# Moving delta matmuls, SiLU, input blocks and LayerNorm statistics to other units of a fused Mamba and MoE loop

**Profile.** The page is one execution under the profiler, slowest core; times in us unless marked ns, Lnnn a source line. Parts: engine busy times, 40 slices in busy tenths (PEclk is TensorE's granted clock), DMA queues, the critical chain, the costliest instruction groups (busy, mean ns, idle before and its releaser), DMA issues.

```text
span 4618.6 us, 54757 instructions
## 1 busy us (share of the span) xinstructions
PE 3859.4 (84%) x13450; PEld 1909.7 (41%) x13450; DVE 3776.3 (82%) x4143; ACT 3095.4 (67%) x4810; POOL 3482.4 (75%) x1644
## 2 busy tenths in 40 slices
PE   4888887888888888888888888887888888888877
PEld 2344443433434343444434344343434434343444
DVE  5898988989888888989889898888889888898810
ACT  4677767677677766767676676777667676766733
POOL 3788787878778787887879787787878878787800
PEclk8989898888889888889889888898888889898889
DMA  5444453544445354444535344453544445354411
GB/s 125 112 121 110 109 134 99 134 106 125 104 113 133 102 130 108 122 111 108 134 97 138 104 123 105 114 133 102 128 107 125 109 110 133 98 136 106 120 39 52
DMA packets 210634, 521.90 MB, mean 113 GB/s; under 512 B 45914, under 2 KB 73186, under 8 KB 210116
## 3 DMA queue, kind: packets, MB, share of 16 engines
q1 hardware_dynamic: 210244, 517.63, 44.2%
HBM read 235.26 MB, written 11.67 MB: 53 GB/s over the span
## 4 chain that ended last, share of the span: by engine, by line
PE 40%; DVE 20%; issue 17%; ACT 12%; POOL 4%; SPq 4%; DMA 2%; DVEq 1%; ACTq 0%; POOLq 0%
PE bank L466 13%; PE bank L475 13%; DVE ring L845 11%; PE ybank L441 4%; SPq L1161 4%; POOL ring L1053 3%; PE bank L487 3%; PE bank L413 2%; DVE bank L807 2%; ACT g L689 2%; DVE acc L873 2%; DVE ring L828 2%; PE bank L430 2%; DVE bank L818 1%; PE bank L451 1%
## 5 line engine op out<-in xcount | busy, mean ns | idle before, releaser
L1053 POOL TENSOR_TENSOR ring<-ring,BC 128x1024 f32<-128x1024 f32 x1024 | 2216.4, 2180 | 787.0 <-DVE ring L845 786.7
L845 DVE TENSOR_TENSOR_SCAN ring<-dA,h,ring 128x512 f32<-128x512 f32 x2048 | 2479.1, 1265 | 330.4 <-ACT dA L679 310.4
L679 ACT ACTIVATE dA<-rep,Asc 128x512 f32<-128x512 f32 x2051 | 1366.0, 685 | 799.7 <-DVE ring L845 757.0
L466 PE MATMUL bank<-tT,w1b 128*128 128x512 f32 x2208 | 1159.1, 670 | 210.4 <-ACT g L689 88.4
L475 PE MATMUL bank<-w2b,g 128*128 128x256 f32 x4288 | 1142.2, 427 | 161.2 <-ACT g L694 70.8
L1041 POOL TENSOR_TENSOR ring<-rep,BC 128x2048 f32<-128x2048 f32 x257 | 1164.3, 4531 | 86.6 <-DMA rep<-dd 56.2
L475 PEld LDWEIGHTS bank<-w2b,g 128*128 128x128 f32 x4288 | 910.8, 217 | 495.5 <-issue 304.4
L466 PEld LDWEIGHTS bank<-tT,w1b 128*128 128x128 f32 x2208 | 442.8, 212 | 896.4 <-issue 736.2
L441 PE MATMUL ybank<-ring,sel 128*32 128x512 f32 x4096 | 639.1, 662 | 149.7 <-DVE zs L854 111.4
L828 DVE TENSOR_TENSOR ring<-rep,bank 128x2048 f32<-128x2048 f32 x257 | 582.0, 2264 | 26.5 <-DMA rep<-dd 21.3
L689 ACT ACTIVATE g<-bank,b 128x512 f32<-128x512 f32 x536 | 355.0, 683 | 295.3 <-PE bank L466 292.6
(11 more groups left out here) (117 smaller groups left out, 2354.4 us busy)
## 6 DMA issues: line engine op xcount, KB each, us to landing
rep<-dd SPq DMA_DIRECT2D x2064, 128.0 KB, 2.3
w1b<-in_w SPq DMA_DIRECT2D x138, 512.0 KB, 3.5
w2b<-in_w SPq DMA_DIRECT2D x138, 512.0 KB, 3.5
BC<-bc_rows SPq DMA_DIRECT2D x268, 256.0 KB, 7.3
xln<-in_x SPq DMA_DIRECT2D x18, 512.0 KB, 5.5
out<-acc SPq DMA_DIRECT2D x18, 512.0 KB, 4.3
x<-in_x SPq DMA_DIRECT2D x17, 512.0 KB, 6.4
bc_rows<-dbl SPq DMA_DIRECT2D x17, 128.0 KB, 2.3
```

What stands on the lines that cost most here:

```text
L466: ins = pe.matmul(ps[:, :], w1b[:, k, tok(hb)], tT[:, k, :], start=(k == 0), stop=(k == KD - 1))
L679: act.activation(dA[DA_BANK[i]][:, :], rep[:, un // UG % 2, jj, 0, :], ACT.Exp, scale=Asc[:, a:a + 1]).then_inc(dA_done, 1)
L845: dve.tensor_tensor_scan(s, dA[DA_BANK[i]][:, :], s, h[:, k, i:i + 1], ALU.mult, ALU.add).then_inc(scan_done, 1)
L1053: pool.tensor_tensor(products(pu, 2 * half, 2), states(pu, 2 * half, 2), row, ALU.mult).then_inc(hc_done, 1)
```

**Old kernel.**

| | before |
|---|---|
| time, median of 3 | 4627.38 us (4619.75 to 4628.57) |
| profiled execution, time | 4620.44 us |
| its span | 4618.6 us |
| TensorE (PE) busy | 3859.4 us, 84% |
| VectorE (DVE) busy | 3776.3 us, 82% |
| GpSimd (POOL) busy | 3482.4 us, 75% |
| ScalarE (ACT) busy | 3095.4 us, 67% |
| mean granted TensorE clock | 0.89 |
| chain that ended last, by engine | PE 40%, DVE 20%, issue 17%, ACT 12%, POOL 4%, SPq 4%, DMA 2% |

**Reference program.**

```python
# layer 1: bidirectional-difference Mamba, on LayerNorm(x)
xz = einsum('bld,ed->bel', LN(x), in_proj_w);  x, z = split(xz)
x = silu(causal_conv1d(x, conv_w, conv_b))                 # 512 channels, 4 taps
for r in (1, 2):                                            # two branches
    dt, B, C = split(einsum('bdl,kd->bkl', x, xr_proj_w))   # 16, 16, 16 rows
    delta = softplus(dtr_proj_w @ dt + dtr_proj_b)
    h_t = exp(delta*A) * h_{t-1} + delta*x*B_t              # 16 states for each channel
    y_r = sum_n h_t*C_t + Dr*x
x1 = x_in + ((y_1 - y_2) * silu(z)) @ out_proj_w.T
# layer 2: mixture of 8 experts, top 2, on LayerNorm(x1)
t = rmsnorm(LN(x1)) * norm_weight
combine = softmax of the two largest of t @ gate_w.T
out = x1 + LN(x1) + sum_e combine_e * (gelu(t @ W1_e.T + b1_e) @ W2_e.T + b2_e)
```

**Patch.** The places of work in the chunk's 32 units are changed. The SiLU of z goes from unit 8 to 6 and the z blocks from units 4 and 6 to 3 and 4; the copy of the transposed input (hn) goes from 9 to 10, the x blocks from 11, 13, 14, 15 to 11, 12, 15, 16, and the LayerNorm statistics from 1 to 0. Of the eight softplus blocks three are moved: 4 to 7, 13 to 14 and 16 to 15. Inside a unit, the delta matmul on TensorE is issued ahead of the sums and the experts (it was behind them), z and hn behind the experts (they were ahead), and ScalarE does softplus ahead of the experts' work too, and z and hn behind it. GpSimd waits for the B rows of a branch at its own first unit of that branch. No arithmetic is added or taken out.

```diff
-OUT_AT, Z_AT = (2, 3), (4, 6)
+OUT_AT, Z_AT = (2, 3), (3, 4)
-ZSILU_AT = 8
+ZSILU_AT = 6
-LN_AT, XLN_AT, HN_AT = 1, 3, 9
-X_AT = (11, 13, 14, 15)
+LN_AT, XLN_AT, HN_AT = 0, 3, 10
+X_AT = (11, 12, 15, 16)
-DT_AT = {2: (1, 0), 4: (1, 1), 10: (2, 0), 13: (2, 1), 16: (3, 0), 22: (3, 1), 26: (0, 0), 30: (0, 1)}
+DT_AT = {2: (1, 0), 7: (1, 1), 10: (2, 0), 14: (2, 1), 15: (3, 0), 22: (3, 1), 26: (0, 0), 30: (0, 1)}
...
@@ unit_uses: the order in which the banks are taken
     if (un + 2) % UNITS in ON_DVE:
         uses += [("bt", (un + 2) % UNITS)]
+    if un in DT_AT:
+        uses += [("dt", *DT_AT[un])]
     if un in OUT_AT:
         uses += [("out", OUT_AT.index(un))]
-    if un in Z_AT:
-        uses += [("z", 2 * Z_AT.index(un) + i) for i in range(2)]
-    if un == HN_AT:
-        uses += [("hn", k) for k in range(KD)]
...
     uses += ffn_uses(un)
+    if un in Z_AT:
+        uses += [("z", 2 * Z_AT.index(un) + i) for i in range(2)]
+    if un == HN_AT:
+        uses += [("hn", k) for k in range(KD)]
     if un in X_AT:
         uses += [("x", X_AT.index(un))]
-    if un in DT_AT:
-        uses += [("dt", *DT_AT[un])]
...
@@ TensorE, in the loop over units (z_pe and hn_pe moved behind ffn_pe likewise)
+                        if un in DT_AT:
+                            q, br = DT_AT[un]
+                            dt_pe(q, br, k if q else 1 - k, ph)
                         if un >= LAG:
                             nsum(cc, pu - LAG)
...
                         if un in X_AT:
                             x_pe((X_AT.index(un),), ph)
-                        if un in DT_AT:
-                            q, br = DT_AT[un]
-                            dt_pe(q, br, k if q else 1 - k, ph)
...
@@ ScalarE, in the loop over units (z_act and hn_act moved behind ffn_act, silu_act behind x_act)
                             delta_act(NB * (c if q else c + 1), q, br, ph)
+                        if un in DT_AT:
+                            q, br = DT_AT[un]
+                            n = NB * (c if q else c + 1) + q
+                            dt_act(q, br, ph, chain, (rep_in[br], 16 * N4 * N4 * n))
                         if un == XLN_AT:
                             xln_act(c + 1)
...
@@ GpSimd, b_product
-                if un < UQ and ng == 0:
+                if un == next(n for n in ON_POOL if place(n)[1] == br):
                     pool.wait_ge(b_in[br], 16 * N4 * (c + 1))
```

More of the change, by code:

```diff
@@ L136, in freed_about @@
 def freed_about(un, name):
-    return {"bt": un + 1.3, "out": un + 1.9, "w2": un + 1.7, "b2": un + 2, "x": un + 1.7, "dt": un + 2.2,
+    if name[0] == "bt":
+        return (name[1] - 1) % UNITS + 0.3
+    return {"out": un + 1.9, "w2": un + 1.7, "b2": un + 2, "x": un + 1.7, "dt": un + 2.2,
             "lg": un + 1.3}.get(name[0], un + 1.2)
@@ L542, in _ @@
                             out_pe(c, (OUT_AT.index(un),), ph)
[L543 to L547, removed]
                         if un == T_AT:
@@ L556, in _ @@
                         ffn_pe(c if un >= FFN_AT else c - 1, un, ph)
+                        if un in Z_AT:
+                            b = 2 * Z_AT.index(un)
+                            z_pe((b, b + 1), ph)
+                        if un == HN_AT:
+                            hn_pe(c + 1, ph)
                         if un in X_AT:
                             x_pe((X_AT.index(un),), ph)
-                        if un in DT_AT:
-                            q, br = DT_AT[un]
-                            dt_pe(q, br, k if q else 1 - k, ph)
                         if un == XP_AT:
@@ L747, in _ @@
                             ybar_act(c)
[L748 to L752, removed]
+                        if un == T_AT:
+                            t_act(ph)
                         if un == TOP_AT:
@@ L756, in _ @@
                             acc_act(c)
-                        if un == T_AT:
-                            t_act(ph)
                         if un == CT_AT:
@@ L761, in _ @@
                         ffn_act(un, ph)
+                        if un in Z_AT:
+                            b = 2 * Z_AT.index(un)
+                            z_act((b, b + 1), ph)
                         if un == ZSILU_AT:
                             zsilu_act(ph)
-                        if un == SILU_AT:
-                            silu_act(1 - k, ph)
+                        if un == HN_AT:
+                            hn_act(ph)
                         if un in X_AT:
@@ L768, in _ @@
                             x_act(c + 1, 1 - k, b, ph, chain, *([ph.freed(("x", b - 2))] if b >= 2 else []))
[L769 to L772, removed]
+                        if un == SILU_AT:
+                            silu_act(1 - k, ph)
                         if un == XP_AT:
```

**Forecast.** VectorE's scans were taken to bound the pace when nothing is late, with lateness from ScalarE behind TensorE. Savings of 105, 59 and 62 us made about 225 us gross; a quarter, 55 us, kept gave 4572 us, range 4500 to 4640.

**After the run.** Faster: a run takes 1.1% less time than it did.

The changed kernel takes 4576.49 us (median of 4 runs, 4569.94 to 4584.75) against 4625.73 us before (4619.75 to 4628.57): ratio 0.9894 with a 95% interval of 0.9882 to 0.9906, or 49 us less. The profiled execution took 4574.71 us, its span is 4572.9 us, and the mean granted clock is 0.893, as before.

The account below looks back on a forecast made before the run.

Parts of the forecast that it names:

- held the likeliest: Whole kernel: chance of faster 0.72, of no change 0.10, of slower 0.18.
- gross saving of 225 us: Whole kernel: about 225 us of waits removed by early softplus and moved blocks, before any comes back.
- softplus 105: VectorE's softplus wait: early delta matmul and softplus, with three blocks moved, remove two thirds of 157.6 us, about 105 us.
- decays 59: Units 9 and 10: half of the waits of 2.08 and 5.28 us saved, times 16 chunks, 59 us.
- x blocks 62: Wait of 3.86 us behind the x block and GELU of unit 13, saved by moving that place: 62 us.
- a quarter was kept: Whole kernel: most of the gross sum comes back as other waits; a quarter, 55 us, stays.
- The reason given: TensorE near 88% busy in middle slices pushes expert products and sums back; ScalarE is short of order, not time.
- The prediction's strongest way to a slower kernel: Unit 8's softplus copy delays SyncE's weight load; early delta matmuls wait for a bank: 80 us more, 4707 us; slower 0.18.
- the 3 us that were feared: TensorE in unit 10 waits some 3 us for the weight load that SyncE holds behind 16 spreading DMAs.

**Why the prediction was right, and where a step was wrong.**

The time of 4576.49 us lies 4 us from the forecast of 4572, and it fell, as was held the likeliest. The forecast was a gross saving of 225 us in three terms (softplus 105, decays 59, x blocks 62), of which a quarter was kept. None of the three terms came out as written, and the quarter was a guess without a working, so that the hit within 4 us is luck. What came out by its mechanism is the main cause.

The main cause was named rightly: the delta matmul and softplus, issued early inside their unit, remove VectorE's wait for softplus. With nothing else changed, this order took the kernel from 4627.66 to 4568.57 us (ratio 0.9867); in the changed kernel, with the late order put back, the time is 4610.16 us. The term of the sum was too small: two thirds of the 157.6 us, 105 us, were counted as removed, and 145.6 us went.

The two other terms were wrong. The moves of the SiLU of z (unit 8 to 6) and of hn (9 to 10) were to save half of two waits for decays, 59 us. VectorE's wait for decays fell by 4.8 us only (310.4 to 305.6). Over all chunks the waits in units 9 and 10 fell by 88.6 us (135.3 to 46.7), more than forecast, but in units 5, 6 and 7 they rose from 33.7 to 125.4 us. With z, hn and the statistics back at their old places, and the rest as changed, the waits of unit 5 (44.9 us) and unit 7 (25.3 us) fell to 11.3 and 0, those of unit 9 came back, unit 6 stayed as it was (54.3 us), and the kernel took 4552.89 us: together these moves cost 24 us. The step that failed is that a wait goes when the block ahead of it is moved; the block holds up ScalarE in its new unit too.

The x blocks were to save 62 us. VectorE's wait for them rose from 87.5 to 185.0 us. With the x blocks in their old units the wait was still 170.1 us and the kernel took 4598.14 us, so their new units do help, by 22 us: VectorE waits for decays 305.6 us with them and 321.4 without, for the experts' second products 188.6 and 195.2 us, and its small comparison `eq` takes 20.8 and 28.6 us. Most of the rise comes from the other moves. By unit, the rise is 33.4 us in unit 12 and 61.3 us in units 16 and 17, where VectorE waited for no x block before; the wait of 61.0 us in unit 14 became one of 64.0 us in unit 13. The part of unit 12 goes when z, hn and the statistics are put back (47.6 to 14.2 us), and likewise when the late order is. The wait of unit 16 falls from 35.9 to 7.0 us with the late order: there early softplus of unit 15 stands ahead of the x block of unit 15. With that softplus block back in unit 16, still early, it is unit 16 that has no such wait, and unit 17 has 46.6 us instead of 25.4.

That a large part of what was gained would come back was right. The reason given was half wrong. It was put to TensorE, near 88% busy, whose work moved forward would push back the experts' products and sums (its busy share between 500 and 4000 us is 85%). With the new order alone, 133.6 us of softplus wait went and 78.0 us came back: 21.4 us as waits for x blocks and 56.6 us as waits for decays. The first part is TensorE's. With TensorE's order alone changed, the wait for x blocks is already 108.3 us (87.5 before), and ScalarE waits for the experts' first products 333.5 us where it waited 292.6. The second part is ScalarE's one queue. With TensorE's order alone VectorE waits for decays 296.6 us, with ScalarE's order too 367.0 us, as softplus in unit 4 now stands ahead of an expert's bias and GELU and of the decays behind them (in unit 6, a wait of 4.16 us where 2.11 us were before). The strongest proof is the changed kernel with its softplus blocks back in the old units 4, 13 and 16, but still early. VectorE waits for softplus 18.2 us, and the kernel takes 4628.73 us, no faster than before; in unit 14, behind softplus and GELU of unit 13, the wait for decays is 63.1 us instead of 26.3. The new units 7, 14 and 15 are free of that: none has an expert's bias or GELU on ScalarE. They are worth 52 us once z, hn and x lie where the change puts them, and the prediction had them only as a part of the softplus term.

The prediction's strongest way to a slower kernel was that the softplus block moved from unit 4 to 7 would hold up a weight load on SyncE, for 80 us in all. Its time, 4707 us, lay outside the stated range of 4500 to 4640 us. The hold-up did happen in part. TensorE's timeline of the changed kernel in unit 10:

```profile
2559.61 5.19 PE L477 MATMUL bank<-w2b,g 128*128 128x256 f32 x16 [3.64 <-DMA w2b<-in_w]
```

It waits 3.64 us for the second weights in this chunk, the 3 us that were feared. While VectorE is in unit 10, TensorE waits for these weights for 21.2 us over all chunks, and for none before. With the softplus blocks back in their old units this wait is gone and the wait for decays in unit 10 is 15.3 us instead of 41.7. It is gone too with z, hn and the statistics back, so the moved block alone doesn't make it. Over the span TensorE's wait for these weights did not grow (57.7 us before, 51.9 after), as it fell from 52.7 to 27.3 us in unit 30. So the 80 us of loss did not come.

Every expert has a GELU, in units 1, 5, 9, 13 and so on. The units right behind one hold 206.1 us of the 310.4 us that VectorE waited for decays before. ScalarE's timeline before, in units 9 and 10, shows one, with its table loads:

```profile
2047.55 0.69 ACT L689 ACTIVATE g<-bank,b 128x512 f32<-128x512 f32 x1 [3.87 <-PE bank L466]
2048.33 1.28 ACT L694 ACT_TABLE_LOAD   x1
2049.63 1.91 ACT L694 ACTIVATE g<-g 128x2048 f32<-128x2048 f32 x1
2051.55 1.28 ACT L695 ACT_TABLE_LOAD   x1
2052.85 2.73 ACT L679 ACTIVATE dA<-rep,Asc 128x512 f32<-128x512 f32 x4
```

ScalarE first stands 3.87 us behind TensorE's expert product, and then for 4.52 us (2048.33 to 2052.85) no decay can be made. VectorE has three banks of decays to live on, 3.8 us of scans at 1265 ns each; its wait of 5.28 us in unit 10 ends at 2053.57, right behind the first of these decays. So both have a part in it, TensorE by the order of its queue and ScalarE by its own work. The Trainium skill, "ScalarE: Activation LUTs", section "What ACT_TABLE_LOAD costs", gives 1283 ns for a load and the trace agrees, with 1283 ns for each of 343 loads. The same section adds a drain of some 1380 ns for each switch; here the activation starts 0.02 us behind the load, so this switch took 1.3 us, and the measurement decides.

**What to carry to other kernels.**

A block on an in-order queue that feeds the pacing engine shouldn't be moved by the wait that it shows: add up all waits of the pacing engine, before and after, as a wait that vanishes (157.6 to 18.2 us) can leave the time where it was. Where one engine feeds a second and that one the pacing engine, as here TensorE, ScalarE and VectorE, try issuing early on the first what the second stands waiting for (the delta matmul alone was worth 40 us); then keep such blocks out of units in which the middle engine has long work already. Moves in one schedule don't add: the same three blocks in new units were worth 52 us beside the other moves, while the whole change gained nothing over the early order alone (4576.49 against 4568.57 us, a difference about as large as the scatter of the runs). The fastest kernel measured had the early order, the new units for softplus and x, and z, hn and the statistics in their old places: 4552.89 us.

**What the runs showed of the hardware.**

A tiny instruction of VectorE took up to ten times its own time when GpSimd was at work. `eq` compares two small SBUF operands, 128x64 elements, once in a chunk and once more behind the loop. Its own rows, of the kernel before and of the changed kernel with softplus back in its old units (minimum, median, maximum in ns):

```profile
L909 DVE TENSOR_TENSOR eq<-iota,i x17: 225/1208/1234, 149.6 to 4441.0; 128x64 f32<-128x64 f32 x17
```

```profile
L911 DVE TENSOR_TENSOR eq<-iota,i x17: 225/2239/2254, 153.8 to 4444.6; 128x64 f32<-128x64 f32 x17
```

The timeline of the latter kernel, VectorE and GpSimd at the same moment:

```profile
2572.17 2.06 DVE L911 TENSOR_TENSOR eq<-iota,i 128x64 f32<-128x64 f32 x1
...
2571.98 4.29 POOL L1055 TENSOR_TENSOR ring<-ring,BC 128x1024 f32<-128x1024 f32 x2
```

`eq` starts 0.19 us after the first of two C products of GpSimd (mean 2180 ns each) and ends at 2574.23, about when that product ends (2571.98 + 2.18 = 2574.16). With z, hn and the statistics put back it meets the end of such a product:

```profile
2528.76 0.27 DVE L911 TENSOR_TENSOR eq<-iota,i 128x64 f32<-128x64 f32 x1
...
2526.77 4.32 POOL L1055 TENSOR_TENSOR ring<-ring,BC 128x1024 f32<-128x1024 f32 x2
```

Here the product ends at about 2528.95, and `eq` takes 0.27 us. The Trainium skill, "SBUF — State Buffer", section "Who interferes with whom", says that a VectorE instruction with two SBUF inputs contends with a GpSimd instruction that reads SBUF, and calls the port pair that they share an exclusive lock; these rows agree. In all eight kernels each of the 16 executions inside the loop ends 0.07 to 0.12 us behind the end of a GpSimd product, and the 17th, with no GpSimd instruction beside it, takes 0.22 to 0.23 us. The scans and B products of VectorE have one input in PSUM, and their means (1265 and 2264 ns) are the same within 2 ns in the kernel before and in the slowest of the changed ones. Where `eq` falls thus moved the busy sum of VectorE by 13.0 us between the changed kernel and the one with softplus back in its old units (20.8 to 33.8), a quarter of their difference of 52 us.
